# Weight loads, weight splits and routing shares moved between the stages of a decoder layer

### What does this kernel compute?

```python
def attn(x):                                  # cross attention: k, v of ctx, q, k, v with biases, rmsnorm weights
    q, k, v = x @ Wq, x @ Wk, x @ Wv          # 16, 4 and 4 heads of 128
    q, k = norm(q), norm(k)
    p = softmax(q @ k.T / sqrt(128) + mask)   # the mask in cross attention alone
    return (p @ v).reshape(B, T, -1) @ Wo

def moe_forward(x):                           # E = 8, F = 192
    scores = einsum('bsd,ed->bse', x, w_gate_router)
    topk_scores, topk_idx = top_k(scores, 2)
    topk_probs = softmax(topk_scores)
    weights = sum(topk_probs[..., None] * one_hot(topk_idx, E), axis=-2)
    hidden = silu(einsum('bsd,efd->bsef', x, w_gate_proj)) * einsum('bsd,efd->bsef', x, w_up_proj)
    return einsum('bsef,edf,bse->bsd', hidden, w_down_proj, weights)

x = layernorm(x + attn(x))
x = layernorm(x + xattn(x, ctx_2048, mask))
x = layernorm(x + moe_forward(x))
```

### What does the change do?

- Key and value weights of cross attention have a place of their own and are loaded in the third tile of the stage before; cross attention waits for them and no longer loads them.
- In both attention stages the loads for later stages are issued after the store of the first batch's last heads instead of ahead of the loop.
- The down weights have a place of their own for the high part and are split in eight pieces in tiles 3 to 10 of the routing stage. The first of four tiles of gate and up weights is loaded at the start of the experts' stage instead of in the routing stage, and split last; the plan is formed behind all splits.
- The read of the list by expert is issued at the end of the routing stage.
- The shares of all 25 tiles are computed at once, on GpSimd, behind the last scatter of answers; VectorE waits for them ahead of the tail.

```diff
-GATE_UP_AT = DOWN_AT - GATE_UP_BYTES
-QUERY_AT = OUT_AT - OUT_BYTES
+DOWN_HI_AT = DOWN_AT - DOWN_BYTES
+GATE_UP_AT = DOWN_HI_AT - GATE_UP_BYTES
+QUERY_AT = 147424
+CONTEXT_AT = QUERY_AT + OUT_BYTES
 
 
...
+class ContextWeights:
...
+    def __init__(self, nc, ctx, weights):
+        self.raw = sbuf_at(nc, "context_w_raw", [P, 2 * self.PER_BLOCK, MODEL_TILES, self.WIDTH], CONTEXT_AT, F32)
+        self.landed = [ctx.enter_context(nc.semaphore(f"context_w_landed{n}")) for n in range(2 * self.PER_BLOCK)]
+        self.rows = [w.rearrange("(t p) c -> p t c", p=P) for w in weights]
+
+    def load(self, sp):
+        for n in range(2 * self.PER_BLOCK):
+            c = n % self.PER_BLOCK * self.WIDTH
+            sp.dma_start(self.raw[:, n, :, :], self.rows[n // self.PER_BLOCK][:, :, c:c + self.WIDTH]
+                         ).then_inc(self.landed[n], 16)
...
-    STAGE, SLOTS = (512, 5) if cross else (1024, 3)
-    stage = sbuf(nc, stage_scope, f"{tag}_w_stage", [P, SLOTS, STAGE])
-    if cross:
-        assert SLOTS * STAGE <= 2 * PER_GROUP * keys
-        stage_scope.close()
+    STAGE, SLOTS = (512, 1) if cross else (1024, 3)
+    if not cross:
+        stage = sbuf(nc, stage_scope, f"{tag}_w_stage", [P, SLOTS, STAGE])
...
     def staged(n):
+        if cross:
+            return weights.raw[:, n, :, :]
         return stage[:, n % SLOTS, :].rearrange("p (t c) -> p t c", t=MODEL_TILES)
...
-            for n, (src, cols) in enumerate(chunks):
-                wait(sp, w_lo_ready, n - SLOTS + 1)
-                sp.dma_start(staged(n), src).then_inc(w_in[n % SLOTS], 16)
-                if cross and n == SLOTS - 1:
-                    load_later()
-            prefetch(sp)
+            if cross:
+                load_later()
+            else:
+                for n, (src, cols) in enumerate(chunks):
+                    wait(sp, w_lo_ready, n - SLOTS + 1)
+                    sp.dma_start(staged(n), src).then_inc(w_in[n % SLOTS], 16)
...
                                      ).then_inc(o_stored[g % 2], 16)
+                        if isinstance(j, int) and j == 0 and g == GROUPS - 1:
+                            sp.wait_ge(w_lo_ready, len(chunks))
+                            prefetch(sp)
             for n in range(2):
                 sp.wait_ge(o_stored[n], 16 * BATCH * GROUPS // 2)
 
...
                 for n in range(first, due):
-                    act.wait_ge(w_in[n % SLOTS], 16 * (n // SLOTS + 1))
+                    if cross:
+                        act.wait_ge(weights.landed[n], 16)
+                    else:
+                        act.wait_ge(w_in[n % SLOTS], 16 * (n // SLOTS + 1))
...
             for n in range(TILES):
+                if n == 2:
+                    prefetch(sp)
                 if n + 2 < TILES:
                     for c in range(CHUNKS):
...
+        self.tokens_of = tile("tokens_of", [P, P])
+        self.behind = tile("behind", [P, TOKEN_TILES])
+        self.ratio = tile("ratio", [P, TOKEN_TILES])
+        self.total = tile("total", [P, TOKEN_TILES])
+        self.tokens_in = ctx.enter_context(nc.semaphore("routing_tokens_in"))
+        self.behind_ready = ctx.enter_context(nc.semaphore("routing_behind_ready"))
...
-                    prefetch(sp)
+                    experts.load_gate_up(sp, range(1, MODEL_TILES))
...
+                    if c == 3 and 3 <= n < 3 + experts.DOWN_PIECES:
+                        experts.split_down_hi(act, n - 3)
...
-                wait(dve, share_steps, SHARE_STEPS * n)
-                dve.tensor_tensor(behind[:, :], best[:, 1:2], best[:, 0:1], ALU.subtract).then_inc(behind_ready, 1)
+                dve.tensor_tensor(routing.behind[:, n:n + 1], best[:, 1:2], best[:, 0:1],
+                                  ALU.subtract).then_inc(routing.behind_ready, 1)
...
+                if 3 <= n < 3 + experts.DOWN_PIECES:
+                    experts.split_down_lo(dve, n - 3)
...
-            def shares(n):
-                done = SHARE_STEPS * n
-                pool.wait_ge(behind_ready, n + 1)
-                pool.tensor_tensor(ratio[:, :], r.euler[:, 0:1], behind[:, :], ALU.pow).then_inc(share_steps, 1)
-                pool.wait_ge(share_steps, done + 1)
-                pool.tensor_scalar(total[:, :], ratio[:, :], 1.0, None, ALU.add).then_inc(share_steps, 1)
-                pool.wait_ge(share_steps, done + 2)
-                pool.tensor_tensor(r.share[:, n, 0:1], total[:, :], consts.neg_one[:, 0:1],
-                                   ALU.pow).then_inc(share_steps, 1)
-                pool.wait_ge(share_steps, done + 3)
-                pool.tensor_tensor(r.share[:, n, 1:2], r.share[:, n, 0:1], ratio[:, :],
-                                   ALU.mult).then_inc(share_steps, 1)
...
-                if n > 0:
-                    shares(n - 1)
             scatter(TILES - 3)
             scatter(TILES - 2)
-            shares(TILES - 1)
             scatter(TILES - 1)
             pool.wait_ge(scattered, 16 * TOP * TILES)
+            pool.wait_ge(plan_steps, 14)
+            pool.indirect_dma_start(
+                out=r.tokens_of[0:ROUTED_TILES, :], out_offset=None, in_=holders.rearrange("(b c) o -> b (c o)", c=P),
+                in_offset=bass.IndirectOffsetOnAxis(ap=r.block_of[0:ROUTED_TILES, 0:1], axis=0)
+            ).then_inc(r.tokens_in, 16)
...
+        self.d_hi = sbuf_at(nc, "experts_d_hi", [P, 2, EXPERTS, MODEL], DOWN_HI_AT)
+        self.gu_hi_late = sbuf_at(nc, "experts_gu_hi_late", [P, 2, 2, units], OUT_AT)
...
+    DOWN_PIECES = 8
+
+    def down_piece(self, d, n):
+        flat = d[:, :, :, :].rearrange("p a e d -> p (a e d)")
+        size = 2 * EXPERTS * MODEL // self.DOWN_PIECES
+        return flat[:, n * size:(n + 1) * size]
+
+    def split_down_hi(self, act, n):
+        if n == 0:
+            act.wait_ge(self.d_landed, 16 * len(self.d_pieces))
+        act.activation(self.down_piece(self.d_hi, n), self.down_piece(self.d_raw, n),
+                       ACT.Copy).then_inc(self.d_hi_ready, 1)
+
+    def split_down_lo(self, dve, n):
+        dve.wait_ge(self.d_hi_ready, n + 1)
+        dve.tensor_tensor(self.down_piece(self.d_lo, n), self.down_piece(self.d_raw, n),
+                          f32(self.down_piece(self.d_hi, n)), ALU.subtract).then_inc(self.d_ready, 1)
+
+    def load_gate_up(self, sp, tiles):
+        for m in tiles:
...
-    pieces = [(gu_raw[:, m, side, :], gu_hi[:, m, side, :], gu_lo[:, m, side, :]) for m in range(MODEL_TILES) for side in range(SIDES)]
-    GU_PIECES = len(pieces)
-    PLAN_AFTER = GU_PIECES // 2
-    for part in range(2):
-        for e0 in range(0, EXPERTS, 4):
-            pieces.append([d[:, part, e0:e0 + 4, :].rearrange("p e d -> p (e d)") for d in (d_raw, d_hi, d_lo)])
+    SPLIT_ORDER = [(m, side) for m in (1, 2, 3, 0) for side in range(SIDES)]
+    pieces = [(gu_raw[:, m, side, :], gu_hi[m][:, side, :], gu_lo[:, m, side, :]) for m, side in SPLIT_ORDER]
...
+            weights.load_gate_up(sp, range(1))
...
-            pool.indirect_dma_start(
-                out=tokens_of[0:ROUTED_TILES, :], out_offset=None, in_=holders.rearrange("(b c) o -> b (c o)", c=P),
-                in_offset=bass.IndirectOffsetOnAxis(ap=routing.block_of[0:ROUTED_TILES, 0:1], axis=0)
-            ).then_inc(tokens_in, 16)
...
+            r = routing
+            pool.wait_ge(r.behind_ready, TOKEN_TILES)
+            pool.tensor_tensor(r.ratio[:, :], r.euler[:, :], r.behind[:, :], ALU.pow).then_inc(share_steps, 1)
+            pool.wait_ge(share_steps, 1)
+            pool.tensor_scalar(r.total[:, :], r.ratio[:, :], 1.0, None, ALU.add).then_inc(share_steps, 1)
+            pool.wait_ge(share_steps, 2)
+            pool.tensor_tensor(r.share[:, :, 0], r.total[:, :],
+                               consts.neg_one[:, 0:1].to_broadcast([P, TOKEN_TILES]), ALU.pow).then_inc(share_steps, 1)
+            pool.wait_ge(share_steps, 3)
+            pool.tensor_tensor(r.share[:, :, 1], r.share[:, :, 0], r.ratio[:, :], ALU.mult).then_inc(share_steps, 1)
...
-                    pe.wait_ge(w_ready, len(pieces))
+                    pe.wait_ge(weights.d_ready, weights.DOWN_PIECES)
...
-            pe.wait_ge(w_ready, GU_PIECES)
+            pe.wait_ge(w_ready, len(pieces))
...
-            act.wait_ge(weights.d_landed, 16 * len(weights.d_pieces))
-            for n, (raw, hi, _) in enumerate(pieces):
-                if n < GU_PIECES:
-                    act.wait_ge(weights.gu_landed[n], 16)
+            for (m, side), (raw, hi, _) in zip(SPLIT_ORDER, pieces):
+                act.wait_ge(weights.gu_landed[2 * m + side], 16)
...
-                if n == PLAN_AFTER:
-                    keep_plan()
+            keep_plan()
...
+            dve.wait_ge(share_steps, 4)
```

More of the change, by code:

```diff
@@ L85, in raw_and_lo @@
     return sbuf_at(nc, f"{name}_raw", shape, offset, F32), sbuf_at(nc, f"{name}_lo", shape, offset)
+class ContextWeights:
+    PER_BLOCK = 4
+    WIDTH = MODEL // PER_BLOCK
+    def __init__(self, nc, ctx, weights):
```

(75 more changed lines are left out.)

### What did one profiled run look like?

How to read it: one execution, slowest core, us unless ns; L and a number is a source line. 1 busy time by engine, 2 the same in 40 slices (tenths; PEclk the granted TensorE clock), 3 DMA queues, 4 the chain that set the end, 5 groups by cost and what they waited for, 6 DMA issues and landing times. The chain is left out here.

```text
span 3606.0 us, 64771 instructions
## 1 busy us (share of the span) xinstructions
PE 3307.4 (92%) x18183; PEld 2734.6 (76%) x18183; DVE 1881.1 (52%) x3532; ACT 1944.0 (54%) x6966; POOL 1729.6 (48%) x2071
## 2 busy tenths in 40 slices
PE   7999999999799999958999999999999989976990
PEld 5777777777688888847888888888888768865880
DVE  3333333333444444426776777677677645545446
ACT  5666666666533433435666666666666622214442
POOL 2555555555222222225677667667666614434441
PEclk8999999999899999979999999999999989988995
DMA  4111111111445445464333333333333255532338
GB/s 137 36 38 36 35 38 39 36 34 36 136 150 161 141 150 163 140 188 99 80 88 79 80 80 89 76 80 86 80 80 83 51 183 127 127 75 84 122 119 301
DMA packets 579238, 357.34 MB, mean 99 GB/s; under 512 B 303673, under 2 KB 535328, under 8 KB 578734
## 3 DMA queue, kind: packets, MB, share of 16 engines
q1 hardware_dynamic: 561134, 312.77, 31.4%
q0 software_dynamic: 10784, 29.95, 2.6%
q10 hardware_dynamic: 7200, 13.11, 1.0%
HBM read 215.95 MB, written 139.79 MB: 99 GB/s over the span
## 5 line engine op out<-in xcount | busy, mean ns | idle before, releaser
L757 POOL TENSOR_TENSOR cross_p<-cross_p,cross_inv_sum 100x722 f32<-100x722 f32 x256 | 356.4, 1392 | 20.1
L53 PE MATMUL cross_work<-cross_w_hi,cross_c_hi 128*128 128x512 f32 (+1 forms) x768 | 315.9, 411 | 21.6 <-DVE cross_w_lo L663 21.6
L754 POOL TENSOR_TENSOR cross_inv_sum<-cross_row_sum,neg_one 100x2 f32<-100x2 f32 x256 | 178.7, 698 | 324.0 <-ACT cross_p L616 324.0
L616 ACT ACTIVATE cross_p<-cross_p,cross_neg_max 100x361 f32<-100x361 f32 x512 | 300.5, 591 | 58.3 <-DVE cross_neg_max L711 58.3
L53 PE MATMUL self_work<-self_w_hi,self_x_hi 128*100 128x512 f32 x768 | 313.0, 407 | 10.4 <-ACT self_w_hi L574 6.2
L55 PE MATMUL self_work<-self_w_hi,self_x_lo 128*100 128x512 f32 x768 | 305.6, 398 | 0.0
L54 PE MATMUL self_work<-self_w_lo,self_x_hi 128*100 128x512 f32 x768 | 305.2, 397 | 0.0
L55 PE MATMUL cross_work<-cross_w_hi,cross_c_lo 128*128 128x512 f32 (+1 forms) x768 | 304.1, 396 | 0.0
L54 PE MATMUL cross_work<-cross_w_lo,cross_c_hi 128*128 128x512 f32 (+1 forms) x768 | 302.8, 394 | 0.0
L707 DVE SCALAR_TENSOR_TENSOR cross_p<-cross_scores,cross_q_norms,cross_mask 100x361 f32<-100x361 f32 x512 | 277.8, 584 | 18.3 <-PE cross_scores L55 18.3
L719 DVE TENSOR_TENSOR cross_pT_lo<-cross_turn,cross_pT_hi 128x400 fp32r<-128x400 f32 (+1 forms) x384 | 216.2, 570 | 124.8 <-ACT cross_pT_hi L630 115.5
(11 more groups left out here) (258 smaller groups left out, 10234.4 us busy)
## 6 DMA issues: line engine op xcount, KB each, us to landing
heads<-self_o SPq DMA_DIRECT2D x128, 200.0 KB, 2.4
self_out_h_raw<-heads SPq DMA_DIRECT2D x100, 256.0 KB, 4.0
queries_hi<-self_out_qT_hi SPq DMA_DIRECT2D x100, 256.0 KB, 2.3
queries_lo<-self_out_qT_lo SPq DMA_DIRECT2D x100, 256.0 KB, 2.8
cross_q_hi<-queries_hi SPq DMA_DIRECT2D x128, 200.0 KB
cross_q_lo<-queries_lo SPq DMA_DIRECT2D x128, 200.0 KB
heads<-cross_o SPq DMA_DIRECT2D x128, 200.0 KB, 2.6
cross_out_h_raw<-heads SPq DMA_DIRECT2D x100, 256.0 KB, 4.4
```

The costliest lines, as they stand in the source:

```text
L53: pe.matmul(out, sh, mh, start=first, stop=False)
L616: last = act.activation(p_sb[0:SEQ, g % P_BUFS, h, :], p_sb[0:SEQ, g % P_BUFS, h, :], ACT.Exp, bias=neg_max[0:SEQ, g % P_BUFS, h:h + 1], a ...
L754: pool.tensor_tensor(inv_sum[0:SEQ, g % P_BUFS, here], row_sum[0:SEQ, g % P_BUFS, here], neg_one[0:SEQ, 0:len(heads)], ALU.pow).then_inc(i ...
L757: pool.tensor_tensor(p_sb[0:SEQ, g % P_BUFS, here, :], p_sb[0:SEQ, g % P_BUFS, here, :], inv_sum[0:SEQ, g % P_BUFS, here].unsqueeze(2).to_ ...
```

### How fast was the old version?

| what | us |
|---|---|
| time, median of 3 (lowest to highest) | 3600.66 (3600.44 to 3604.09) |
| the profiled execution: its own time, and its span in the trace | 3607.74, 3606.0 |
| busy in the span: PE, PEld | 3307.4 (92%), 2734.6 (76%) |
| busy in the span: DVE, ACT, POOL | 1881.1 (52%), 1944.0 (54%), 1729.6 (48%) |
| cross attention begins to load / PE's first matmul there | 1581.22 / 1594.39 |
| last scatter of the routing stage / ACT's first split in the experts' stage | 3235.39 / 3244.07 |
| POOL power over 128x4 values (self_inv_sum), mean | 1.008 |
| DVE down split (experts_d_lo), 4 pieces from 3260.04 on, median of one | 2.272 |

### Faster or slower?

Change in run time: -0.75%.

| | kernel before | changed kernel |
|---|---|---|
| time, median of 4 (lowest to highest), us | 3601.34 (3600.44 to 3604.09) | 3575.65 (3572.84 to 3581.33) |
| ratio, 95% interval | | 0.9925 (0.9913 to 0.9938) |
| the profiled execution: its time, its span | 3607.74, 3606.0 | 3574.74, 3572.9 |
| busy in the span: PE, DVE, ACT, POOL | 3307.4, 1881.1, 1944.0, 1729.6 | 3305.4, 1883.7, 1943.7, 1678.0 |

The change is 25.7 us faster (22 to 31 by the interval). No engine has less work but GpSimd. TensorE is busy 2.0 us less in a span 33.1 us shorter, so nearly all of the gain is waiting. The two traces differ by 33.1 us, more than the medians, since the profiled execution of the kernel before took 6 us more than its median.

The account below looks back on a forecast made before the run. The prediction took waiting for transfers to bound the kernel at both ends of the change's reach. Gains of 1 + 18 + 6.4 + 9 less 4 + 5 and 1 made about 25 us, so 3576 us, range 3562 to 3590.

Parts of the forecast that it names:

- Self attention's wait: Self attention, second batch: TensorE's 6.44 us wait for tokens behind the prefetch was to go, 6.4 us gained.
- Cross attention's queries: Cross attention's start: the 18.03 us wait for the first queries' norms goes; moved loads meeting second-batch traffic give 4 us back.
- The stall of both second batches: Both attention stages: moved prefetches stall second batches by the 24 us removed; with routing's 9 us eaten, about 3608 us.
- Early key and value weights: Cross attention's start: loading these weights earlier removes only the traffic beside the context, 1 us gained.
- 1 us lost in the projection: Projection before cross attention: eight more issues there were to cost 1 us.
- The gather of the experts' first rows: Between routing and experts: without down splits and with the plan last, the gather comes about 9 us earlier for TensorE.
- The routing shares: Start of the tail: two powers over 25 values, 4 to 6 us each, were to delay it some 5 us.

### Why the forecast time came out, and which of its steps did not

The main cause of the 25.7 us is the order of the loads on one queue. With that alone changed (weights for later stages issued behind the first batch instead of ahead of the loop, in both attention stages) the kernel took 3584.79 us beside 3602.17, 17.4 us less. With self attention's order put back into the changed kernel it took 3588.75 us, with cross attention's 3584.28, and the changed kernel itself 3575.65. The rest, by the stages in the traces, is the handover from routing to the experts (8.6 us) and fewer bytes in the routing stage's first tiles (6 us), less 3 us for the routing shares, which the tail now waits for.

The forecast was 3576 us, by a sum of about 25 us (24.4 as its terms add up). The time is right, and in part by luck: several terms were off, in both directions, and nearly cancelled.

- **Self attention's wait, counted at 6.4 us: too small.** The step that failed took only TensorE's wait for the second batch's tokens. In the 10 us with the wait the granted clock was 0.50 and in the next 10 us 0.83, where the changed kernel shows 1.00 in both. In the three traces with the old order (issued ahead of the loop) the wait was 6.44, 4.42 and 4.57 us, and the stage was 10.5, 7.9 and 8.3 us longer than the changed kernel's: the slow stretch cost 3.5 to 4.1 us beside the wait. Over the traces of all kernels that start alike the new order is worth 9.3 us.
- **Cross attention's queries, counted at 18 us less 4 back: the direction was right, the net too large.** TensorE's wait of 18.03 us for the norms of the first queries went, and with the old order put back 16.7 us returned; in another trace with the old order it was 15.3. But the 8 MB of output and down weights then stand ahead of the second batch's stores: ScalarE waits 5.55 us for a buffer and TensorE 5.6 us for ScalarE. The loads of context for the third batch are issued 28.9 us earlier than in the kernel before, those for the fifth only 22.1 us earlier, so 6.8 us are given back. The slow stretch moved too: TensorE's granted clock was 0.65 in the 5 us behind the new stall, and it had been 0.50 and 0.80 in the 10 us behind the old wait. By the runs that differ in the order alone, the stage gains about 8 us by it (8.5 and 7.9), not 14. The stall of both second batches by all that was removed, 24 us, which the prediction named as the other way it could go, did not come: it was 5.6 us here, and in self attention TensorE had no wait for a transfer behind the moved loads.
- **Early key and value weights, counted at 1 us, and 1 us lost in the projection: both too small, their difference right.** TensorE's first matmul of cross attention came 21.5 us after its last work, as before (21.57). With the early weights cross attention is some 3 us shorter than without, against the kernel before 12.6 us shorter instead of 9.6, but two traces of that stage unchanged differ by 3.4 us. The projection that loads them is some 2.5 us longer. Together they bring next to nothing that these traces can show.
- **The gather of the experts' first rows, counted at 9 us with the late gate tile: right.** The rows come 7.7 to 9.7 us earlier after the routing stage's last loads in the runs with this part and the late shares, 8.6 in the mean. In the changed kernel's trace 8.0 us of it lie between ScalarE's first weight split and the end of GpSimd's gather (17.74 against 25.72 us), and the four down splits that left this place had taken VectorE 8.88 us; no run moved them alone. The reason given, VectorE's splits beside the gather (each subtracts the high part of a weight from the raw one), is shown by a run: with the plan (the row numbers of the gather) formed in the middle of the splits the gather was issued 6.3 us earlier and took 6.84 us instead of 0.99, until 0.87 us behind the last split; in the kernel before it took 13.97 us and also ended 0.87 us behind the last one (3269.79 against 3268.92). TensorE's first work on the rows came 0.45 us earlier by it. So an earlier plan brings next to nothing while splits run, and the splits left ahead of the gather set its time. The Trainium skill's page "SBUF — State Buffer", section "Who interferes with whom", says that a VectorE instruction with two inputs in SBUF contends with a GpSimd instruction that reads SBUF. The trace agrees: the splits read the raw weights and their high part there and the gather its row numbers, and it took 13.97 and 6.84 us beside them, 0.99 alone. That it is the reading of the row numbers that waits, no run shows.
- **The routing shares, counted at 5 us of delay: right in kind, somewhat too large.** GpSimd's two powers over 25 values took 4.37 and 4.35 us and the tail waited for them. It starts 2.8 us later behind the last down projection than before. What the move saves was not counted by itself: with the shares computed tile by tile again the tail started 3.7 us earlier, but the gathered rows came 2.9 us later and the routing stage was 2.6 us longer. By this one trace the move is worth its cost at the tail, and some 3 us more.
- **The routing stage, counted at nothing: a term left out.** TensorE's wait of 6.48 us for the turned rows of an early tile, behind ScalarE's 14.18 us wait for heads, was in the trace of before. It came from gate and up weights that stand ahead of those heads in the queue. With one of four tiles of them issued at the stage's end and nothing else changed, the wait was 2.5 us and the stage 6.2 us shorter in the trace; the median time fell by 3.7 us (0.4 to 7.6).

The terms as the stages show them: 9.3 + 8 + 0 + 6 + 8.6 - 3 is about 29 us, inside the 22 to 31 us of the interval and between the medians' 25.7 and the 33.1 by which the two traces differ. The first two, 17.3, agree with the 17.4 us that the order alone gained in time. The forecast was 9 us short in self attention and routing, 2 us too high on the cost of the shares, and 6 us long in cross attention.

What stays open: with the whole change the routing stage's tiles are 0.1 us slower each from the sixth on (2.4 us in all), with TensorE busy throughout and the same instructions; neither the order alone nor the late tile alone shows it. And self attention differs by up to 4 us between traces of the same code, from its first batch on, so single traces do not give a stage to better than that. The early read of the list by expert was not tried by itself.

### What carries over to other kernels?

A large prefetch belongs behind the small loads that the next work needs: that was worth 17.4 us here. After moving it one looks again at what now stands behind it, stores that free a buffer above all: here 6.8 us of what cross attention had gained went that way. A wait of TensorE is priced with the slow stretch behind it, read from the granted clock of the windows that follow: 3.5 to 4.1 us beside waits of 4.4 to 6.4 us here. An indirect gather that GpSimd issues is best placed where VectorE has no run of two-input work from SBUF; issuing it 6.3 us earlier beside such work brought 0.45 us here.

### What did the runs show of the hardware that was not expected?

GpSimd's indirect gather did not slip in between two of VectorE's weight splits that followed each other without a gap. In the kernel before it lay beside seven of them (1.7 to 2.3 us each) for 13.97 us, and with its row numbers formed in the middle of the splits beside four for 6.84 us, and each time it ended 0.87 us behind the last.
